# Decay sums and V rows of a chunked linear-attention scan: made in the projection instead of per chunk piece

## What was changed

The projection makes the decay sums itself: each group of 8 tokens becomes 9 places (a zero, then 8 running sums), scanned once per block and group of heads. The scratch tensor holds K, A, the sums and Q of a piece side by side. The chunk stage's decay tiles have 288 elements instead of 512, and the doubling for micro-steps is done by an overlapping access pattern of the readers. `rr` is two tiles, each chunk's 32 rows contiguous; so is the inverse `ttr`/`tt`. V is projected with tokens on partitions, stored by token, and loaded per head into every second partition of `v2`, whose other partitions stay zero; the copy, the transpose and the storing of V rows in the chunk stage are gone.

```diff
-NSRC = 5
 
 RWQ = HD + CH
 QGW = 1 + CH
 MBN = 2 * HD
+SUB1 = SUB + 1
+KO, AO, GO = 0, PT, 2 * PT
+QO = GO + PT // SUB * SUB1
+SW = QO + PT
...
-        src=(NQ * NG, P, NSRC, QT),
+        src=(NQ * NG, P, NP, SW),
         rec=(NQ * NG, P, NP, PU * RWQ),
         qg=(NQ * NG, P, NP, PU * QGW),
-        lv=(NQ * NG, P, NP, 2 * PU * MI),
+        l=(NQ * NG, P, NP, PU * MI),
+        v=(NQ * NG, QT, P),
...
+            def store_pieces(first, w, t, stored):
+                for c in range(PB):
+                    sp.dma_start(scratch["src"][bass.ds(it, NG), :, s * PB + c, first:first + w].rearrange("g p t -> p g t"),
+                                 t[:, :, c * w:(c + 1) * w]).then_inc(stored, 16)
             sp.wait_ge(silu_v.sem, silu_v.at(n, 1) + 1)
             settle(sp, passed_sp)
-            sp.dma_start(scratch["src"][bass.ds(it, NG), :, 2, cols].rearrange("g p t -> p g t"), vt[:]).then_inc(stored_v, 16)
+            for j in range(NT):
+                sp.dma_start(scratch["v"][bass.ds(it, NG), s * BT + j * P:s * BT + (j + 1) * P, :].rearrange("g t x -> t g x"),
+                             vt[:, j].rearrange("p (g x) -> p g x", g=NG)).then_inc(stored_v, 16)
             if has_q:
                 sp.wait_ge(silu_q.sem, silu_q.at(n, 1) + 1)
                 settle(sp, passed_sp)
-                sp.dma_start(scratch["src"][bass.ds(it, NG), :, 4, cols].rearrange("g p t -> p g t"), qt[:]).then_inc(stored_q, 16)
-            sp.wait_ge(lf_ready.sem, lf_ready.at(n, 1) + 1)
-            settle(sp, passed_sp)
-            sp.dma_start(scratch["src"][bass.ds(it, NG), :, 3, cols].rearrange("g p t -> p g t"), z[:]).then_inc(stored_lf, 16)
+                store_pieces(QO, PT, qt, stored_q)
             sp.wait_ge(kn_ready.sem, kn_ready.at(n, 1) + 1)
             settle(sp, passed_sp)
-            sp.dma_start(scratch["src"][bass.ds(it, NG), :, 0, cols].rearrange("g p t -> p g t"), kn[:]).then_inc(stored_k, 16)
+            store_pieces(KO, PT, kn, stored_k)
             sp.wait_ge(a_ready.sem, a_ready.at(n, 1) + 1)
             settle(sp, passed_sp)
-            sp.dma_start(scratch["src"][bass.ds(it, NG), :, 1, cols].rearrange("g p t -> p g t"), av[:]).then_inc(stored_a, 16)
+            store_pieces(AO, PT, av, stored_a)
+            sp.wait_ge(g9_ready.sem, g9_ready.at(n, NG) + 1)
+            settle(sp, passed_sp)
+            store_pieces(GO, PT // SUB * SUB1, g9[:].rearrange("p g n s -> p g (n s)"), stored_lf)
...
-                    for g in range(NG):
-                        take(vt[:, g, :], ACT.Silu)
+                    act.wait_ge(stored_v, n * (16 * NT) + 1)
+                    for j in range(NT):
+                        take(vt[:, j, :], ACT.Silu)
...
-                    dve.scalar_tensor_tensor(out=z[:], in0=z[:], scalar=0.0, in1=lz[:], op0=ALU.min,
-                                             op1=ALU.subtract).then_inc(lf_ready.sem, 1)
+                    dve.wait_ge(stored_lf, n * 32 + 1)
+                    by_8 = [t[:].rearrange("p g (n s) -> p (g n) s", s=SUB) for t in (z, lz)]
+                    dve.scalar_tensor_tensor(out=g9[:].rearrange("p g n s -> p (g n) s")[:, :, 1:SUB1], in0=by_8[0], scalar=0.0,
+                                             in1=by_8[1], op0=ALU.min, op1=ALU.subtract).then_inc(lf_ready.sem, 1)
...
+                    dve.wait_ge(lf_ready.sem, lf_ready.at(n, 1) + 1)
+                    for g in range(NG):
+                        sums = g9[:, g].rearrange("p n s -> p (n s)")
+                        dve.tensor_tensor_scan(out=sums, data0=keep[:].rearrange("p n s -> p (n s)"), data1=sums, initial=0.0,
+                                               op0=ALU.mult, op1=ALU.add).then_inc(g9_ready.sem, 1)
...
+                    for j in range(NT):
+                        ps = bank_a()
+                        for kd in range(KD):
+                            last = nc.tensor.matmul(ps[:], xnT[:, b, kd, j * P:(j + 1) * P], wv[:, kd, :],
+                                                    start=(kd == 0), stop=(kd == KD - 1))
+                        last.then_inc(act_psum.sem, 1)
...
-    src = sb("src", [P, NB, NSRC, PT])
-    keep = sb("keep", [P, NS, SUB])
-    g8 = sb("g8", [P, PT])
-    gm = sb("gm", [P, 2, PT, 2])
-    dm, he = sb("dm", [P, 2, W]), sb("he", [P, 2, W])
-    en, ff = sb("en", [P, PT, 2]), sb("ff", [P, PT, 2])
+    src = sb("src", [P, NB, SW])
+    dm, he = sb("dm", [P, 2, NS * SUB1]), sb("he", [P, 2, NS * SUB1])
+    en, ff = sb("en", [P, NS * SUB1]), sb("ff", [P, NS * SUB1])
...
-    rr = sb("rr", [P, MI, 2, PU])
+    rr = [sb("rr", [P, PU, MI]), sb("r8", [P, PU, MI])]
...
-                ns = NSRC if has_q else NSRC - 1
-                sp.dma_start(src[:, p % NB, 0:ns, :], scratch["src"][bass.ds(i, 1), :, 0:ns, p * PT:(p + 1) * PT]
-                             .rearrange("a p m t -> p (a m) t")).then_inc(x_in[p % NB], 16)
+                w = SW if has_q else QO
+                sp.dma_start(src[:, p % NB, 0:w], scratch["src"][bass.ds(i, 1), :, p, 0:w]
+                             .rearrange("a p x -> p (a x)")).then_inc(x_in[p % NB], 16)
...
-                    sp.dma_start(ld2[:, half], scratch["lv"][bass.ds(c, 1), :, p, half * RB * 2 * HD:(half + 1) * RB * 2 * HD]
+                    sp.dma_start(ld2[:, half], scratch["l"][bass.ds(c, 1), :, p, half * RB * HD:(half + 1) * RB * HD]
                                  .rearrange("a p x -> p (a x)")).then_inc(left_in[half], 16)
+                    t0 = p * PT + half * RB * CH
+                    for h in range(HG):
+                        sp.dma_start(v2[h * HD + 1:(h + 1) * HD:2, half], scratch["v"][bass.ds(c, 1), t0:t0 + RB * CH, h * HD:(h + 1) * HD]
+                                     .rearrange("a (u t) x -> t (a u) x", t=CH)).then_inc(left_in[half], 16)
...
-                    act.activation(en[:].rearrange("p t m -> p (t m)"), dm[:, b], ACT.Exp, scale=-1.0)
+                    act.activation(en[:], dm[:, b], ACT.Exp, scale=-1.0)
                     act.activation(dm[:, b], dm[:, b], ACT.Exp)
-                    act.activation(ff[:], gm[:, b], ACT.Exp)
+                    act.activation(ff[:], src[:, p % NB, GO:QO], ACT.Exp)
                     act.activation(he[:, b], he[:, b], ACT.Exp).then_inc(exps, 1)
-                    act.activation(vm[:, :, 1], src[:, p % NB, 2, :], ACT.Copy).then_inc(vm_ready, 1)
...
-                gmv = gm[:, b].rearrange("p (n s) m -> p n s m", s=SUB)
-                g8v = g8[:].rearrange("p (n s) -> p n s", s=SUB)
+                ch = Chain(dve, front_steps, j, 2)
                 dve.wait_ge(x_in[p % NB], loads(i, p) * 16 + 1)
-                ch.link(dve.tensor_tensor_scan(out=g8[:], data0=keep[:].rearrange("p n s -> p (n s)"),
-                                               data1=src[:, p % NB, 3, :], initial=0.0, op0=ALU.mult, op1=ALU.add))
                 dve.wait_ge(exps, j + 1)
-                ch.tick(dve.tensor_copy(gm[:, b, :, 1], g8[:]))
-                ch.link(dve.tensor_copy(gmv[:, :, 1:SUB, 0], g8v[:, :, 0:SUB - 1]))
-                gmn = gm[:, b].rearrange("p (n s) m -> p n (s m)", s=SUB)
-                mid = g8v[:, :, SUB // 2 - 1:SUB // 2].to_broadcast([P, NS, 2 * SUB])
-                end = g8v[:, :, SUB - 1:SUB].to_broadcast([P, NS, 2 * SUB])
-                ch.tick(dve.tensor_tensor(dm[:, b].rearrange("p (n s) -> p n s", n=NS), gmn, mid, ALU.subtract))
-                ch.link(dve.tensor_tensor(he[:, b].rearrange("p (n s) -> p n s", n=NS), end, gmn, ALU.subtract))
-                dve.sem_inc(gm_ready, 1)
+                g9 = src[:, p % NB, GO:QO].rearrange("p (n s) -> p n s", s=SUB1)
+                mid = g9[:, :, SUB // 2:SUB // 2 + 1].to_broadcast([P, NS, SUB1])
+                end = g9[:, :, SUB:SUB1].to_broadcast([P, NS, SUB1])
+                ch.tick(dve.tensor_tensor(dm[:, b].rearrange("p (n s) -> p n s", s=SUB1), g9, mid, ALU.subtract))
+                ch.link(dve.tensor_tensor(he[:, b].rearrange("p (n s) -> p n s", s=SUB1), end, g9, ALU.subtract))
+                dve.sem_inc(span_ready, 1)
...
+            def micro(t):
+                v = t.rearrange("p (n s) -> p n s", s=SUB1)[:, :, 0:SUB]
+                return bass.AP(tensor=v.tensor, offset=v.offset, ap=list(v.ap) + [[1, 2]])
+            def halves(t, c):
+                return t.rearrange("p (u c) s m -> p u c s m", c=2)[:, :, c]
...
-                ep, hh = (t[:, b].rearrange("p (t m) -> p t m", m=2) for t in (dm, he))
-                kk = src[:, p % NB, 0, :].unsqueeze(2).to_broadcast([P, PT, 2])
-                aa = src[:, p % NB, 1, :].unsqueeze(2).to_broadcast([P, PT, 2])
-                def half(t, c):
-                    return t.rearrange("p (u c s) m -> p u c s m", u=PU, c=2)[:, :, c]
-                def v3(t):
+                ep, hh, nn, fm = (micro(t) for t in (dm[:, b], he[:, b], en[:], ff[:]))
+                k = src[:, p % NB, KO:AO].rearrange("p (n s) -> p n s", s=SUB)
```

(117 more changed lines are left out.)

16 lines of the change are left out of this document (5 added, 11 removed).

## What the kernel has to compute

```python
q, k, v = silu(x @ Wq), silu(x @ Wk), silu(x @ Wv)
log_f = log_sigmoid(x @ Wf1 @ Wf2);  gamma = -sigmoid(x @ Wg)
k = l2norm(k);  a = k * gamma
def step(S, (q, k, v, a, g)):           # per head
    S1 = S + a (k^T S)
    S2 = exp(g) * S1
    S3 = S2 + a (k^T S2) + k v^T
    return S3, q^T S3
out = stack([0, 0, o], 2).reshape(3N)[-N:] * sigmoid(x @ Wo1 @ Wo2)
y = x + layernorm(out) * ln_w @ Wout + fp8_gemm(x)
```

## Where the time went without the edit

| what | before |
|---|---|
| median time | 5,002.16 us (5,000.72 to 5,009.67) |
| profiled execution | 5,019.14 us, span 5,017.4 us |
| VectorE busy | 3,128.5 us (62%) |
| TensorE busy | 3,018.7 us (60%) |
| GpSimd busy | 2,253.7 us (45%) |
| small copy into the doubled sums, L1004 | 288 ns, 128 times |
| writing `rr`, L1039 and L1040 | 1,456 and 1,215 ns, 128 times each |
| V plane and left rows stored, and loaded again | 128 x 512 KB, and 256 x 256 KB |

### Its profile

How to read it: one execution, slowest core, us unless ns; L and a number is a source line. 1 busy time by engine, 2 the same in 40 slices (tenths; PEclk the granted TensorE clock), 3 DMA queues, 4 the chain that set the end, 5 groups by cost and what they waited for, 6 DMA issues and landing times. The chain is left out here.

```text
span 5017.4 us, 262221 instructions
## 1 busy us (share of the span) xinstructions
PE 3018.7 (60%) x116308; PEld 2287.1 (46%) x116324; DVE 3128.5 (62%) x5289; ACT 1514.9 (30%) x2639; POOL 2253.7 (45%) x1355
## 2 busy tenths in 40 slices
PE   6998799963345554554454555554455567667454
PEld 2443244423345544554444455454455556556332
DVE  3443333317888888888988888888887114445333
ACT  4565355532222222232222233233232210000233
POOL 3655344552566576657655555555555600000000
PEclk9998799986667766777676767676777665557677
DMA  2233322223244444444444544544554444566321
GB/s 91 101 119 116 107 98 104 100 92 117 86 135 160 146 166 147 155 151 159 133 161 148 173 163 170 173 164 170 168 169 164 143 164 134 166 190 208 111 70 53
DMA packets 429751, 695.76 MB, mean 139 GB/s; under 512 B 54756, under 2 KB 266640, under 8 KB 429521
## 3 DMA queue, kind: packets, MB, share of 16 engines
q1 hardware_dynamic: 412373, 681.63, 40.6%
q10 hardware_dynamic: 17148, 11.37, 0.8%
HBM read 336.53 MB, written 322.79 MB: 131 GB/s over the span
## 5 line engine op out<-in xcount | busy, mean ns | idle before, releaser
L1160 PE MATMUL c_psD<-c_lqx,c_rr 32*32 32x48 f32 x16384 | 560.1, 261 | 1352.1 <-DVEq L1050 1339.2
L1160 PEld LDWEIGHTS c_psD<-c_lqx,c_rr 32*32 32x32 f32 x16384 | 512.4, 150 | 1366.3 <-issue 1366.3
L752 POOL TENSOR_TENSOR c_tl<-c_tl,c_tmpg 128x120 f32<-128x120 f32 (+14 forms) x480 | 812.3, 1692 | 37.6
L750 POOL TENSOR_TENSOR c_tmpg<-c_tl 128x120 f32<-128x120 f32 (+14 forms) x480 | 746.9, 1556 | 127.4 <-ACTq L977 99.2
L888 POOL TENSOR_TENSOR c_gi<-c_eye,c_qg 128x512 f32<-128x512 f32 x128 | 142.8, 1116 | 1099.2 <-DMA c_qg<-qg_scr 1090.4
L1160 PE MATMUL c_psC<-c_lqx,c_rr 32*32 32x24 f32 x16384 | 547.4, 224 | 3.3 <-issue 3.3
L1160 PEld LDWEIGHTS c_psC<-c_lqx,c_rr 32*32 32x32 f32 x16384 | 536.3, 160 | 3.7 <-issue 3.7
L930 ACT ACTIVATE c_ysb<-c_psY 128x256 f32<-128x256 f32 (+1 forms) x256 | 113.9, 445 | 1348.4 <-PE c_psY L1171 1347.8
L1171 PE MATMUL c_psY<-c_rc,c_tt 32*32 32x32 f32 (+1 forms) x16384 | 331.0, 244 | 68.3 <-DMA c_rc<-rec_scr 51.5
L1171 PEld LDWEIGHTS c_psY<-c_rc,c_tt 32*32 32x32 f32 x16384 | 301.5, 155 | 84.3 <-issue 75.1
L1191 PE MATMUL c_psB<-c_ld,c_ysb 32*32 32x32 f32 x8192 | 283.0, 206 | 24.9 <-issue 24.9
(11 more groups left out here) (290 smaller groups left out, 8047.7 us busy)
## 6 DMA issues: line engine op xcount, KB each, us to landing
lv_scr<-c_lv SPq DMA_DIRECT2D x128, 512.0 KB, 5.0
c_ld<-lv_scr SPq DMA_DIRECT2D x256, 256.0 KB
mq_scr<-c_mb SPq DMA_DIRECT2D x64, 896.0 KB, 5.1
s_mo<-mq_scr SPq DMA_DIRECT2D x64, 896.0 KB, 4.9
rec_scr<-c_rec SPq DMA_DIRECT2D x128, 384.0 KB, 4.3
c_rc<-rec_scr SPq DMA_DIRECT2D x256, 192.0 KB
c_src<-src_scr SPq DMA_DIRECT2D x64, 640.0 KB, 7.0
c_src<-src_scr SPq DMA_DIRECT2D x64, 512.0 KB, 5.0
```

What stands on the lines that cost most here:

```text
L750: ch.link(eng.tensor_tensor(t, col, row, ALU.mult))
L752: ch.link(eng.tensor_tensor(acc, acc, t, ALU.add))
L1160: last = nc.tensor.matmul(ps[r, o:o + n], rr[r, :, k, u], lqx[r, u, x:x + n], start=True, stop=True)
```

## Measured

Run time went up by 1.0%.

The changed kernel took 5,063.5 us at the median (5,046.65 to 5,075.91, four runs) against 5,005.91 us for the kernel before. The ratio is 1.0104, 95% interval 1.0086 to 1.0122: slower by 1%, where 8% faster was forecast.

A forecast was written before the change was run, and what follows sets the result against it. The prediction took VectorE to bound the chunk stage, about 2,700 of 5,002 us. It summed 5,002 - 550 (VectorE saving) + 150 (loads 130, projection 20) to about 4,600 us, and predicted 4,590 us, from 4,420 to 4,790.

The forecast's parts named there:

- VectorE's saving: Chunk stage: less VectorE work, 4.0 to 4.6 us a piece, nearly all on the path, 510 to 590 us over 128 pieces.
- The term for the loads: Chunk stage, SyncE's queue: 8 more V issues a piece at 0.43 us, 3.4 us; charged 1 us a piece, 130 us.
- the four operations that the change removes: Chunk stage, VectorE: scan 1,117 ns, large copy 853, transpose of V 667, small copy 288; 2.9 us a piece.
- the two subtractions: Chunk stage, VectorE: 288 elements instead of 512, from 1,157 and 1,240 ns in proportion, saving 1.05 us a piece.
- the split and the contiguous rows: Chunk stage, VectorE: one doubled product split in two and weight rows written contiguously, together nothing to 0.6 us saved a piece.
- the four scans per block: Projection, VectorE: 5 to 10 us a block, mostly hidden behind the next block's transposes; 20 us over 16 blocks.
- The other side: Chunk stage: 131,072 packets of 128 bytes delay left operands and source pieces 6 us a piece; about 5,200 us; slower 0.05.

## Looking back

### Why the prediction was wrong

The forecast was 4,590 us, 473 us below the measured 5,063.5. About 108 of these are the V loads, allowed for with 130 us and measured at 238. Most of the other 365 are VectorE's saving: it was counted as 550 us, and even with V in one load VectorE's busy time fell by only 341 us and the time of its stretch by 224. That the kernel came out slower and not faster is due to the V loads.

- **What bounds the kernel.** The prediction held that VectorE bounds the chunk stage and almost never rests, so that what is taken off it is taken off the time. Its own row, 172.7 us busy in a stretch of 200, leaves 27 us of rest, and over the whole stretch in which the 128 pieces are made VectorE rested 399 us before the change: it already waited for others. It was the busiest engine, but little of what was taken off it came off the time: in that stretch it was busy 2,337 us before and 1,961 after, while the stretch went from 2,736 to 2,690 us. The saved time became waits of VectorE, for source pieces (95 to 264 us), for the inverse at the ends of items (56 to 158) and for the exponentials (53 to 118).
- **The main cause: the V loads.** V comes in four loads per half piece, and they stand in SyncE's queue between the left rows and the right rows, ahead of the next source piece. Where no new pieces are made, in the last two items, a half piece's loads for the map products took 4.4 us to issue, against 1.6 before. With one contiguous load of the same bytes in place of the four (the rows then hold other tokens), the kernel took 4,825.9 us in place of 5,063.5: 238 us, and the outcome turns from 1% slower to 3.6% faster. In the stretch that makes pieces the V issues occupy the queue for 668 us, and with one load for 120 (sums of the trace's rows). TensorE's waits for the right rows, the other operand of the map products, whose load stands behind V's, are 51.5 us before, 214.6 after and 73.4 with one load; VectorE's waits for source pieces are 95, 264 and 103. With four loads but packets of 1 KB in place of 128 bytes it took 5,027.3 us, so the splitting costs 201 us and the small packets 36. Whether it is the number of loads or that each writes fewer partitions (16 in place of 64) stays open. Splitting the old kernel's own left load into four, with nothing else changed, cost it 60 us. With GpSimd's solve rounds left out, where VectorE is idle for more than half of the stretch, the changed kernel was 344 us slower than the old one (4,576.4 against 4,231.9), and 476 us slower than itself with one load (4,100.2; one run each).
- **The term for the loads was mis-sized.** The prediction saw this cost: eight more issues a piece at 0.43 us, 3.4 us of queue time, of which it charged 1 us, about 130 us in all, with no row for that share. It took the 0.43 us from a load into all 128 partitions. A V issue, into 16, occupies the queue for 0.73 us in the stretch that makes pieces, so eight are 5.8 us a piece, and four V loads in place of one cost 238 us, 1.9 us a piece. The two profiled executions differ by 221 us: 178 lie in that stretch (2,690 against 2,512) and 48 in the last two items (286 against 238 with one load, 236 before), less 4 in the projections.
- **The saving on VectorE was mis-sized.** It was summed as 4.0 to 4.6 us a piece, 510 to 590 us, from mean durations. Measured, it is 376 us, 2.9 us a piece. The means hold a charge that isn't the operation's own: while GpSimd solves, an operation on 16 elements takes 2.03 us instead of 0.19. Leaving the solves out takes 945 us off VectorE in the old kernel and 956 in the new one, so that charge stayed in full when operations left or shrank. Without the solves the four operations that the change removes take 2.0 us a piece, where the prediction counted 2.9, and the two subtractions shrink by 0.49 us, where it counted 1.05. With the solves the two subtractions, 512 to 288 elements, fell by 15% and 9% instead of 44%, and a product split in two cost 1,110 ns for each half, 1,206 as a whole before; the prediction had counted the split and the contiguous rows together as at worst nothing. The Trainium skill, "SBUF — State Buffer", section "Who interferes with whom", says that a VectorE instruction with two inputs in SBUF contends with a GpSimd instruction that reads SBUF, and calls the contention an exclusive lock. The trace agrees: 2.03 us beside a GpSimd operation of 2.22 us, while the transposes, with one input, stay at 0.70 us.
- **Even with cheap loads, part is lost.** With one V load in place of four the stretch that makes pieces is 224 us shorter than before (2,736 to 2,512), with 341 us less VectorE work. The rest are waits, for the exponentials (107.8 us in all, 53 before) and the inverse (105.2, 56 before) above others. The wait for the inverse has a source of its own: ScalarE's copy into `ttr`, 128 times, takes 1.06 us after, where each chunk's rows lie together and it writes with a stride of 32 elements, and about 0.6 us before; no run changed that layout alone. With the solves left out VectorE's wait for it is likewise 103 us after and 56 before, with one V load or four. The prediction had no term for this copy. What would take these waits away was not tried.
- **The projection was about right.** The prediction gave 20 us to the four scans per block; the projections ended 24 us later.
- **The other side was named but judged unlikely.** The prediction's counter-case was that the 131,072 packets of 128 bytes keep the DMA queues so long that left operands and source pieces arrive 6 us late per piece, about 5,200 us. Late loads were the right kind of cause; the packets were not, as 1 KB packets gave back 36 us and one load in place of four 238. The chances, 0.05 for slower and 0.01 for the same, were too small.

### What to carry to other kernels

Before a change takes work off the busiest engine, add up what one period costs on the next cycles too, the issuing queue among them, in order and with its waits: a load that is split in four is four issues in series in front of everything behind them in its queue (2.9 us here, against 0.50 for one load of the same bytes). For an engine that shares with another one, count a removed operation at its duration when undisturbed (the minimum in the trace, or a stretch in which the other engine rests), and count operations as well as elements. Here the two kernels differ by 3.0 us of VectorE's time a piece without GpSimd's solves and by 2.9 with them, where the means had given 4.0 to 4.6. A fill or drain stretch, in which one cycle runs alone, shows that cycle's own period before and after.

### What the runs showed of the hardware that was not expected

VectorE's two-input operations take turns with GpSimd's: 16 elements took 0.19 us with GpSimd at rest and 1.36 and 2.03 us with it solving, and the solves as a whole cost VectorE 945 to 956 us in both kernels. It is not only these: the large copy into the doubled sums, with one input, took 0.853 us on average, with 0.294 as the shortest of 128 and 1.96 as the longest, and 0.329 on average with the solves left out.

A load's time in SyncE's queue differs with its shape: 0.73 us for 128 packets of 128 bytes into 16 partitions, 0.65 for 16 packets of 1 KB into 16 partitions, 0.50 for 64 KB into 32 partitions and for 64 KB into 64, 0.43 for a load into all 128. Why is not settled by these runs. The Trainium skill, "SBUF — State Buffer", section "The DMA setup-cost knee", puts most of a DMA's fixed cost into completion and about 50 ns and a few hundred ns into the setup. The trace shows issues of 0.43 to 0.73 us one behind the other. In this kernel, where one queue issues all of these loads in order, it was this smaller part that counted: four issues in place of one, with the same bytes and packets and fewer partitions each, cost 201 us.
